# Normalisation and sampling positions: image in four pieces, indices and weights in two sets of rows

**Profile.** The page is one execution under the profiler, slowest core; times in us unless marked ns, Lnnn a source line. Parts: engine busy times, 40 slices in busy tenths (PEclk is TensorE's granted clock), DMA queues, the critical chain, the costliest instruction groups (busy, mean ns, idle before and its releaser), DMA issues. The chain is left out here.

```text
span 36907.5 us, 608874 instructions
## 1 busy us (share of the span) xinstructions
PE 27018.7 (73%) x140200; PEld 17762.7 (48%) x140200; DVE 33252.0 (90%) x31271; ACT 26940.4 (73%) x65684; POOL 28447.7 (77%) x17524
## 2 busy tenths in 40 slices
PE   4577777777767777677777777777777777776666
PEld 3345553555535555355544555445554455534444
DVE  2289997999969999799987999799997999979999
ACT  1168885788848888488875888668885888845555
POOL 6569993899929999299974999569993899936665
PEclk7789998899989999899998999889998899987777
DMA  4356664666646666466654666556664666644444
GB/s 120 91 172 201 205 205 140 196 203 205 204 139 197 204 205 201 141 198 205 204 185 154 199 205 205 161 178 202 204 205 135 201 204 204 204 127 154 161 163 156
DMA packets 3067315, 6684.61 MB, mean 181 GB/s; under 512 B 645626, under 2 KB 1424348, under 8 KB 3058532
## 3 DMA queue, kind: packets, MB, share of 16 engines
q1 hardware_dynamic: 2624228, 5467.96, 44.9%
q0 software_dynamic: 442368, 1208.55, 11.4%
HBM read 6049.07 MB, written 625.80 MB: 181 GB/s over the span
## 5 line engine op out<-in xcount | busy, mean ns | idle before, releaser
L1417 POOL TENSOR_TENSOR f_hc<-f_hs,f_hc 128x1024 f32<-128x1024 f32 x8192 | 19405.7, 2369 | 1842.0 <-DVE f_hs L1365 1713.1
L1365 DVE TENSOR_TENSOR_SCAN f_hs<-f_da,f_hs,f_pb 128x512 f32<-128x512 f32 x15872 | 19495.9, 1265 | 0.0
L1251 ACT ACTIVATE f_da<-f_dt,aneg 128x512 f32<-128x512 f32 x16384 | 10902.7, 713 | 2740.9 <-DVE f_hs L1365 2699.8
L1103 PE MATMUL f_py<-ident,f_hc 128*128 128x128 f32 x65536 | 9747.3, 297 | 1430.7 <-POOL f_hc L1417 1424.3
L1092 PE MATMUL f_pb<-f_parts,sel 96*128 96x512 bf16 x16384 | 6539.7, 419 | 5666.1 <-DVE f_hs L1365 5642.0
L1376 DVE TENSOR_TENSOR f_pb<-f_pb,f_dtu 128x1024 f32<-128x1024 f32 x8192 | 9915.1, 1210 | 290.0 <-PE f_pb L1092 280.2
L1103 PEld LDWEIGHTS f_py<-ident,f_hc 128*128 128x128 f32 x65536 | 8387.8, 154 | 2834.3 <-POOL f_hc L1417 2305.1
L1405 POOL DMA_INDIRECT f_g<-table,f_now x8064 | 7888.7, 978 | 2290.7 <-issue 1395.1
L1270 ACT ACTIVATE f_g<-f_g,f_wrow 128x64 f32<-128x64 f32 x32256 | 8391.9, 336 | 0.0
L1092 PEld LDWEIGHTS f_pb<-f_parts,sel 96*128 96x128 bf16 x16384 | 1620.6, 101 | 9568.3 <-DVE f_hs L1365 8643.9
L1135 PE MATMUL f_pcv<-f_smp,f_wc 128*64 128x128 f32 x16128 | 2688.1, 310 | 133.2 <-ACT f_smp L1278 104.7
(11 more groups left out here) (198 smaller groups left out, 22267.3 us busy)
## 6 DMA issues: line engine op xcount, KB each, us to landing
f_hc<-crows SPq DMA_DIRECT2D x8192, 512.0 KB, 3.6
ysum<-f_ybuf SPq DMA_DIRECT2D x1024, 256.0 KB, 4.1
f_ybuf<-ysum SPq DMA_DIRECT2D x768, 256.0 KB, 4.3
f_g<-table,f_now POOLq DMA_INDIRECT x8064
table<-a_rows SPq DMA_DIRECT2D x32, 2112.0 KB, 15.5
gatebuf<-e_gate SPq DMA_DIRECT2D x256, 256.0 KB, 2.1
h_sm<-ysum SPq DMA_DIRECT2D x224, 256.0 KB, 3.0
h_gate<-gatebuf SPq DMA_DIRECT2D x224, 256.0 KB, 3.1
```

The source lines that it names most:

```text
L1103: last = pe.matmul(py[:, b * P:(b + 1) * P], hc[:, p, at:at + P], ident[:, :], start=(p == 0 and j == 0 and b == 0), is_transpose=True, st ...
L1251: act.activation(da[:, n % 4, :], dt[:, x.slot, :], ACT.Exp, scale=keep["aneg"][:, x.k * DST + n:x.k * DST + n + 1])\
L1365: dve.tensor_tensor_scan(turn(hs[:, n, :], x), turn(da[:, at, :], x), turn(pb[:, at, :], x), 0.0 if begins else hs[:, n, last_col:last_col ...
L1417: pool.tensor_tensor(hc[:, p, :], hs[:, 2 * p:2 * p + 2, :].rearrange("p a b -> p (a b)"), hc[:, p, :], ALU.mult).then_inc(s["hc_ready"], 1)
```

**Timings so far.**

| what | us |
|---|---|
| median of 3 executions | 36925.23 |
| lowest and highest | 36909.04 and 36945.83 |
| profiled execution, its own time | 36909.33 |
| profiled execution, span | 36907.5 |
| VectorE busy | 33252.0 (90%) |
| this stage for the last image, first instruction to the next stage's first | 123.7 |
| in it: VectorE busy from 28535 to 28655 us | 60.7 |

**Reference program.**

```python
def _gn(v, G=32, eps=1e-5):
    g = v.reshape(B_, G, C_ // G, H_, W_)
    m = jnp.mean(g, axis=(2, 3, 4), keepdims=True)
    s = jnp.var(g, axis=(2, 3, 4), keepdims=True)
    return ((g - m) / jnp.sqrt(s + eps)).reshape(v.shape)
...
off = jnp.einsum('nchw,oc->nohw', inputs, w_grid) + b_grid[None, :, None, None]
...
px = (gx + 1.0) * 0.5 * (W - 1)        # gx, gy: base + tap shift + off
py = (gy + 1.0) * 0.5 * (H - 1)
...
return tap(x0, y0, wx0 * wy0) + tap(x1, y0, wx1 * wy0) + tap(x0, y1, wx0 * wy1) + tap(x1, y1, wx1 * wy1)
...
x = x + _L0_conv_ref(_gn(x), ...)      # layer 0
x = x + _L1_conv_ref(_gn(x), ...)      # layer 1
```

**Patch.** The load of the image becomes eight transfers, a quarter of each half at a time, each quarter with its own semaphore; statistics wait for each quarter, and the norm is written in four instructions. The offsets get a third buffer. The 20 steps behind the offsets are written once for each of two sets (rows 0 to 31 of each half, then rows 32 to 63), on half as many elements in two segments; the first set begins behind the fourth group, and the offsets of the fifth to seventh group are taken within it. The stores of indices and weights become two each. The integer copy of the positions now lies in `whi` instead of `wts`.

```diff
@@ -202,7 +202,9 @@
     GRP = 8
     NG = HR // GRP
     PAR = H * 2 * TAPS
-    STEPS_OF_INDEX, STEPS_OF_ALL = 16, 21
+    SETS = 2
+    PIECE = HALF // 4
+    INDEX_STEPS, SET_STEPS = 16, 20
     with ExitStack() as ctx:
         sb = lambda name, shape, dt=F32: ctx.enter_context(nc.sbuf_tensor(fresh("a_" + name), shape, dt))
         xh = sb("xh", [P, HALF])
@@ -215,19 +217,22 @@
         low = sb("low", [P, PAR])
         wlo = sb("wlo", [P, PAR])
         whi = sb("whi", [P, PAR])
-        lowi = wts[:, 0:PAR].bitcast(I32)
+        whole = whi[:, :].bitcast(I32)
         t = stat_tiles(nc, ctx, HCH, "a_")
         ptr = ctx.enter_context(nc.psum_tensor(fresh("a_ptr"), [P, 2, GRP * P], F32))
-        poff = ctx.enter_context(nc.psum_tensor(fresh("a_poff"), [P, 2, N], F32))
-        names = ("x_loaded", "cst_loaded", "pad_ready", "norm_ready", "group_ready", "rows_ready", "pos_ready",
+        poff = ctx.enter_context(nc.psum_tensor(fresh("a_poff"), [P, 3, N], F32))
+        names = ("x_loaded0", "x_loaded1", "x_loaded2", "x_loaded3", "cst_loaded", "pad_ready", "norm_ready", "group_ready", "rows_ready", "pos_ready",
                  "base_ready", "steps", "table_stored", "plan_stored") + STAT_SEMS
         with phase(nc, *names) as (block, sems):
             s = dict(zip(names, sems))
 
             @block.sync
             def _(sp):
-                sp.dma_start(xh[0:C, :], io["x"][img][:, 0:HALF]).then_inc(s["x_loaded"], 16)
-                sp.dma_start(xh[C:P, :], io["x"][img][:, HALF:L]).then_inc(s["x_loaded"], 16)
+                for q in range(4):
+                    for half in range(2):
+                        at = half * HALF + q * PIECE
+                        sp.dma_start(xh[half * C:(half + 1) * C, q * PIECE:(q + 1) * PIECE],
+                                     io["x"][img][:, at:at + PIECE]).then_inc(s[f"x_loaded{q}"], 16)
                 for dst, src in ((avg, io["gn_avg"]), (wg, io["wg"]), (bg, io["bg"]), (pos, io["base"])):
                     sp.dma_start(dst[:, :], src).then_inc(s["cst_loaded"], 16)
 
@@ -243,12 +248,14 @@
                         for q in range(2):
                             sp.dma_start(tab[1 - q:W + 1 - q, y0:y1, q * 2 * C:(q + 1) * 2 * C], pairs)\
                                 .then_inc(s["table_stored"], 16)
+                for part in range(SETS if spill else 0):
+                    for name, tile, per, done in (("irows", idx, TAPS, INDEX_STEPS), ("wrows", wts, 4 * TAPS, SET_STEPS)):
+                        sp.wait_ge(s["steps"], 1 + SET_STEPS * part + done)
+                        at = slice(part * HR // SETS * per, (part + 1) * HR // SETS * per)
+                        halves = lambda a: a.rearrange("p (s n) -> p s n", s=2)[:, :, at]
+                        sp.dma_start(halves(io[name]), halves(tile[:, 0:H * per])).then_inc(s["plan_stored"], 16)
                 if spill:
-                    sp.wait_ge(s["steps"], STEPS_OF_INDEX)
-                    sp.dma_start(io["irows"], idx[:, 0:H * TAPS]).then_inc(s["plan_stored"], 16)
-                    sp.wait_ge(s["steps"], STEPS_OF_ALL)
-                    sp.dma_start(io["wrows"], wts[:, :]).then_inc(s["plan_stored"], 16)
-                    sp.wait_ge(s["plan_stored"], 32)
+                    sp.wait_ge(s["plan_stored"], 16 * 2 * SETS)
                 sp.wait_ge(s["table_stored"], 16 * 8)
 
             @block.gpsimd
@@ -260,14 +267,15 @@
             def _(pe):
...
-                pe.wait_ge(s["norm_ready"], 1)
                 for g in range(NG):
+                    pe.wait_ge(s["norm_ready"], g // 2 + 1)
                     if g >= 2:
                         pe.wait_ge(s["rows_ready"], g - 1)
-                        pe.wait_ge(s["pos_ready"], 2 * (g - 1))
+                    if g >= 3:
+                        pe.wait_ge(s["pos_ready"], 2 * (g - 2))
                     for j in range(GRP):
                         blk = xh[:, (g * GRP + j) * P:(g * GRP + j + 1) * P]
-                        pe.matmul(poff[:, g % 2, j * 4 * TAPS:(j + 1) * 4 * TAPS], blk, wg[:, :], start=True, stop=True)
+                        pe.matmul(poff[:, g % 3, j * 4 * TAPS:(j + 1) * 4 * TAPS], blk, wg[:, :], start=True, stop=True)
                         last = pe.transpose(ptr[:, g % 2, j * P:(j + 1) * P], blk, ident[:, :])
                     last.then_inc(s["group_ready"], 1)
 
@@ -286,13 +294,16 @@
 
             @block.vector
             def _(dve):
-                dve.wait_ge(s["x_loaded"], 32)
                 for j in range(HCH):
+                    if j % 4 == 0:
+                        dve.wait_ge(s[f"x_loaded{j // 4}"], 32)
                     dve.bn_stats(t["bn"][:, 6 * j:6 * j + 6], xh[:, j * N:(j + 1) * N]).then_inc(s["bn_ready"], 1)
                 group_stats(dve, None, None, "dve", t, s, None, HCH, eps, avg)
                 dve.wait_ge(s["rstd_ready"], 2)
-                dve.tensor_scalar(xh[:, :], xh[:, :], t["gmean"][:, 0:1], t["rstd"][:, 0:1],
-                                  ALU.subtract, ALU.mult).then_inc(s["norm_ready"], 1)
+                for q in range(4):
+                    piece = xh[:, q * PIECE:(q + 1) * PIECE]
+                    dve.tensor_scalar(piece, piece, t["gmean"][:, 0:1], t["rstd"][:, 0:1],
+                                      ALU.subtract, ALU.mult).then_inc(s["norm_ready"], 1)
 
                 dve.wait_ge(s["cst_loaded"], 64)
                 dve.tensor_scalar(bg[:, :], bg[:, :], 0.5 * (W - 1), None, ALU.mult).then_inc(s["base_ready"], 1)
@@ -301,15 +312,16 @@
                 dve.tensor_tensor(p3, p3, bg[:, None, :].to_broadcast([P, H, 2 * TAPS]), ALU.add)\
                     .then_inc(s["base_ready"], 1)
                 dve.wait_ge(s["base_ready"], 2)
-                for g in range(NG):
+
+                def take_offsets(g):
                     dve.wait_ge(s["group_ready"], g + 1)
-                    off = poff[:, g % 2, 0:GRP * 4 * TAPS].rearrange("p (j s o) -> p s j o", s=2, o=2 * TAPS)
+                    off = poff[:, g % 3, 0:GRP * 4 * TAPS].rearrange("p (j s o) -> p s j o", s=2, o=2 * TAPS)
                     for half in range(2):
                         y = half * HR + g * GRP
                         dve.scalar_tensor_tensor(out=p3[:, y:y + GRP, :], in0=off[:, half], scalar=0.5 * (W - 1),
                                                  in1=p3[:, y:y + GRP, :], op0=ALU.mult, op1=ALU.add)\
                             .then_inc(s["pos_ready"], 1)
-                dve.wait_ge(s["pos_ready"], 2 * NG)
+
                 at = [0]
 
                 def step(ins):
@@ -317,34 +329,58 @@
                     ins.then_inc(s["steps"], 1)
                     dve.wait_ge(s["steps"], at[0])
 
-
-                step(dve.tensor_scalar(pos[:, :], pos[:, :], -2.0, W + 1.0, ALU.max, ALU.min))
-                step(dve.tensor_copy(lowi, pos[:, :]))
-                step(dve.tensor_copy(low[:, :], lowi))
-                step(dve.tensor_tensor(frac[:, :], low[:, :], pos[:, :], ALU.is_gt))
-                step(dve.tensor_tensor(low[:, :], low[:, :], frac[:, :], ALU.subtract))
-                step(dve.tensor_tensor(frac[:, :], pos[:, :], low[:, :], ALU.subtract))
-
-                step(dve.tensor_scalar(wlo[:, :], low[:, :], 0.0, None, ALU.is_ge))
-                step(dve.scalar_tensor_tensor(out=wlo[:, :], in0=low[:, :], scalar=W - 1.0, in1=wlo[:, :],
-                                              op0=ALU.is_le, op1=ALU.mult))
-                step(dve.tensor_scalar(whi[:, :], low[:, :], -1.0, None, ALU.is_ge))
-                step(dve.scalar_tensor_tensor(out=whi[:, :], in0=low[:, :], scalar=W - 2.0, in1=whi[:, :],
-                                              op0=ALU.is_le, op1=ALU.mult))
-                step(dve.tensor_tensor(whi[:, :], whi[:, :], frac[:, :], ALU.mult))
-                step(dve.tensor_scalar(frac[:, :], frac[:, :], -1.0, 1.0, ALU.mult, ALU.add))
-                step(dve.tensor_tensor(wlo[:, :], wlo[:, :], frac[:, :], ALU.mult))
-
-                step(dve.tensor_scalar(low[:, :], low[:, :], -1.0, W - 1.0, ALU.max, ALU.min))
-                xy = lambda a: a[:, :].rearrange("p (n c) -> p c n", c=2)
-                step(dve.scalar_tensor_tensor(out=frac[:, 0:H * TAPS], in0=xy(low)[:, 1], scalar=float(TW),
-                                              in1=xy(low)[:, 0], op0=ALU.mult, op1=ALU.add))
-                step(dve.tensor_scalar(idx[:, 0:H * TAPS], frac[:, 0:H * TAPS], TW + 1.0, None, ALU.add))
+                def plan(part, between):
+
+                    def of(a):
+                        n = HR // SETS * 2 * TAPS
+                        return a.rearrange("p (s n) -> p s n", s=2)[:, :, part * n:(part + 1) * n]
+
+                    m = HR // SETS * TAPS
+                    mine = slice(part * m, (part + 1) * m)
+
+                    def xy(a, c):
+                        return a[:, :].rearrange("p (s m c) -> p c s m", s=2, c=2)[:, c, :, mine]
+
```

(43 more changed lines are left out.)

**Outcome.** About level: a run takes 0.21% less time than it did.

The changed kernel takes 36859.27 us, median of 11 executions (36822.73 to 36935.12); beside it the kernel before took 36935.75 us, median of 11 (36905.79 to 37035.26). The ratio is 0.9979, with a 95% interval of 0.9971 to 0.9987: 0.21% faster, about 76 us.

What follows compares the result with a forecast made beforehand. The stage was taken as bound by the chain from load to TensorE's groups, then by stores at 348 GB/s. Stores 10.6 us earlier plus 3 to 4 us gave about 14 us a stage, 112 in eight: 36814 us, range 36775 to 36865.

Steps and rivals of the forecast that it cites:

- Statistics under the load: Start of the changed stage: four load pieces let three quarters of the 9.59 us of statistics run under the load, minus 7.2 us.
- The first group behind a quarter of the normalisation: TensorE's first group in the changed stage starts after a quarter of the 4.55 us normalisation: minus 3.4 us.
- The two sets of index and weight steps: End of the changed stage: VectorE ends some 20 us earlier, plan's stores follow the table without gap, 3 to 4 us more.
- The way to a slower kernel: VectorE's half-size steps take as long as whole ones: stage about 9 us later, 37000 us; slower by over 0.2% given 0.03.
- One reading: Changed stage before the table's stores, until 28594 us: the transfer engines were said to be idle during load, statistics, normalisation and groups.
- the term for a stage: Saving forecast for each run of the changed stage, from earlier table stores and the closed gap: about 14 us.
- 112 us in eight: Whole kernel: about 14 us a stage over its eight runs, giving the predicted 36814 us.
- the outcome that was given 0.82: Whole kernel: faster by over 0.2%, chance 0.82.

**Why the prediction held, and where its sum was off.**

The measured 36859.27 us lies in the range given, 36775 to 36865 us, near its upper end and 45 us above the time named, 36814 us. About 10 of the 45 us are the starting point: the forecast was taken from 36925.23 us, a median of three executions, and the kernel before came out at 36935.75 us in 11. The rest is gain that was forecast, 112 us, and not measured, 76 us. A second measurement of the same kernel, 36820.6 us, lies 7 us above the time named.

The main cause of the outcome is the changed stage, which fell from 123.9 to 108.2 us for an image whose plan (indices and weights) is stored and from 116.6 to 99.9 us for the first, 126 us in eight runs; it was so in each of three pairs of traces (126, 126 and 128 us). Point by point:

- Statistics under the load were to give 7.2 us. The normalisation began 8.5 us earlier, 27.2 instead of 35.7 us into the stage. The term was short by 1.4 us, because the load itself was sooner done: in eight transfers its last quarter could be read 21.45 us into the stage, in two transfers the whole 22.86 us into it. The Trainium skill ("Perfetto Trace Analysis", DMA Optimizations) says that splitting transfers may let the task end sooner where the transfer engines are otherwise idle. The trace agrees by these 1.4 us.
- The first group behind a quarter of the normalisation was to give 3.4 us; from the start of the normalisation to the first store of the table of samples it took 20.0 us instead of 23.2, 3.2 us less. Together the table's stores began 11.7 us earlier, where 10.6 was forecast. With load, statistics and normalisation in pieces, and nothing else changed, the stage took 112.6 us, 11.3 us less than before.
- The two sets of index and weight steps were to end VectorE's part some 20 us earlier, ahead of the table's transfers; it ended 94.1 us into the stage instead of 114.7, and the plan's stores followed the table at once. That was to give 3 to 4 us and gave 4.1 (64.8 us from first store to next stage, then 60.7); with the sets, their third offset buffer and their four stores alone the stage took 119.7 us, 4.2 us less than before.
- The way to a slower kernel, half-size steps as long as whole ones, did not come: two halves of 1.36 us stand where one step of 2.56 us stood, 0.16 us more.
- One reading was loose, and nothing in the sum hung on it: the transfer engines were called idle up to the table's first store, but the load itself moved 145 to 219 GB/s; they are idle only between the load and that store.

So the term for a stage was mis-sized: 14 us were forecast, 15.7 were measured (16.7 for the first image), 126 us in eight against 112. The step that failed is the last, from "112 us in eight" to the time of the kernel: it let the rest of the program stand still. In the profiled executions the scan stage, which the change does not touch, took 66 us more than before. Some 53 us of them are its scatter, which it had before too: it works in chunks, 32 for each of four directions, and in stretches of its first direction a chunk takes 30.7 us instead of 29.4. In each chunk of 30.7 us TensorE's granted clock stands at 0.50 from 8.7 to 15.5 us into the chunk, and in those looked at one by one VectorE waits 1.1 us for TensorE. The two traces held 7 and 48 such chunks, 9 and 62 us; a second trace of the kernel before, unchanged, held 50, and took 36963.5 us for it. The other 13 us stay open. With VectorE's chunk lengthened to 31.3 us in both kernels by two added memsets, executions agree within 7 us, and the change is worth 112.6 us. The measured 76 us are thus the stage's 126 us less what the scan stage, and some us elsewhere, took in those executions; the second measurement, 114 us, had less of it. Whether the change makes the long chunks a little likelier is not settled: over all executions without memsets the gain is 91 us, give or take 17.

That 112.6 us come so near to the forecast is in part luck: the stage gave 14 us more than forecast, and about as much was lost outside it (8 us in the scan stage, 2 us elsewhere in the traces), which no run explains. It is luck too that the first comparison shows over 0.2%, the outcome that was given 0.82: it shows 0.21%, with 0.13 to 0.29% as its interval, and the scatter of the scan stage, which the forecast did not reckon with, could have put it on either side.

**What to carry to other kernels.**

A stage that stands alone between barriers can be forecast from its own rows: take the start of its longest transfer and what ends behind that transfer, and ask of each edit which of the two it moves. Then look at whether the rest of the program holds still: sum every stage in both traces, since the scatter of a stage that nobody edited can take away half of a gain of 0.3% (here 126 us in the stage, 56 us in the span). Where two engines share a loop with almost no slack, read the distances of successive turns one by one; a run of equal, longer turns is a rhythm. Making the turn of the engine that sets the pace longer than the rhythm, in both kernels, is a way to measure an edit without it; here it made both kernels over 1.6 ms longer, and showed 112.6 of the 126 us.

**What the runs showed of the hardware.**

- The scan loop has two lasting rhythms with the same instructions, 29.4 and 30.7 us a chunk, and what tells them apart is where in the chunk TensorE's clock falls. In all 225 long chunks of six traces, of four kernels, the granted clock was 0.50 (1.2 of 2.4 GHz) for 6.7 to 6.8 us of the stretch from 8.7 to 15.5 us into the chunk; in 56 chunks of 29.8 or 29.9 us it was so for 2.1 to 3.1 us of it, in the 979 others, 29.4 us on average, not at all. Those others had half clock too, 5.6 us of it a chunk on average, but at other places; in the two shown VectorE was busy all through it. In the long chunks shown TensorE did 27 matmuls in the 6.8 us at half clock, and at full clock 39. Runs lasted from 2 to 29 chunks and ended by themselves or with the direction. The Trainium skill ("TensorE: Matmul & The Clock Gate", What's actually happening) names two clock levels, 1.2 and 2.4 GHz, and says that the monitor behind them runs freely and does not begin anew with a kernel. The rows agree with two levels, and a free-running monitor would fit that the same kernel had 7 long chunks in one execution and 50 in another. Why the fall comes back to the same place of one long chunk after another was not tested by itself; that no such run forms when the chunk lasts 31.3 us is all that the runs show of it.
- Issuing can be slow behind large stores: eight stores of the table, about 2 MB each, took the sync engine 42 us to issue, and the first store of the indices right behind them 6.16 us, where the three stores after it took 0.6 to 1.4 us. With the pieces of load, statistics and normalisation alone, where the store of the indices came 4.6 us after the last of the table's had been issued, it took 1.79 us. That a full queue holds the issuer is a reading of these rows; no run tested it.
